# Moving part of the second tile's weighted sums from VectorE to TensorE

### What does this kernel compute?

```python
def _attn_pool(x, mask, w_a, b_a, w_b):
    score = jnp.exp((x @ w_a + b_a) @ w_b)
    score = jnp.where(mask == 0, PAD, score)
    p = jax.nn.softmax(score, axis=1)
    return jnp.einsum('bne,bn->be', x, p[..., 0])
mask = jnp.sign(jnp.sum(jnp.abs(x), axis=2))[..., None]
q1 = _attn_pool(x, mask, w1, b1, w2)          # x: 1024 x 50 x 300
q2 = _attn_pool(x, mask, w3, b3, w4)
h = jnp.concatenate([q1, q2], axis=1) @ w5 + b5
f6 = h @ w6 + b6
cross = h[:, iu] * h[:, ju] * g               # 44,850 pairs
f7 = cross @ w7 + b7
out8 = jnp.concatenate([f6, f7], axis=1) @ w8 + b8
z = jnp.einsum('bu,bku->bk', out8, label_embedding)   # 200 label rows a sample
# z and dense_ctx then go through the small top network (512, 256, 1)
```

### Which lines change?

TensorE takes the weighted sums of fields 0 to 19 of the second tile (`t == 1`) for both heads: 40 matmuls of a 128x128 diagonal with 128x300 rows, one for each chunk position of eight consecutive units, added up in two banks of `acc`. ScalarE writes the 40 diagonals, starting one unit ahead, into ten places instead of five. VectorE makes the sums of the other 30 fields and adds TensorE's part once in `pooled`. The plan has four `wsums` items fewer for this tile, so that what follows them in VectorE's order, and the transfers that wait for it, can be placed earlier. ScalarE's fill of the buffer that holds the diagonals waits until they are used.

```diff
-DIAGS = 5
+DIAGS = 10
+PE_FIELDS = 20
+PE1 = 2 * PE_FIELDS
+DVE1 = 2 * FIELDS - PE1
...
     rest = [item for t in range(1, TILES) for item in
-            [("mask", t, 0), ("normalise", t, 0)] + [("wsums", t, h) for h in range(HALVES)] + [("pooled", t, 0)]]
+            [("mask", t, 0), ("normalise", t, 0)] + [("wsums", t, h) for h in range(PE_FIELDS // FG if t == 1 else 0, HALVES)]
+            + [("pooled", t, 0)]]
...
+NORMALISED = next(u for u in range(TOTAL) if ("normalise", 1, 0) in ITEMS[u])
+DIAG_TICK = (NORMALISED + 2) * FINE
+PE_TICK = DIAG_TICK + FINE
+assert PE_TICK + PE1 <= (PART_AT[2] - 5) * FINE
...
-                    sp.wait_ge(wsum_done, wsums_before(1) + 2 * SLAB * (n + 1))
+                    fields = SLAB * (n + 1)
+                    sp.wait_ge(diag_used, sum(PE0) + 2 * min(fields, PE_FIELDS))
+                    if fields > PE_FIELDS:
+                        sp.wait_ge(wsum_done, wsums_before(1) + 2 * (fields - PE_FIELDS))
...
-                        pool.wait_ge(wsum_done, wsums_before(t - 1) + 2 * FG * (n // FG + 1))
+                        pool.wait_ge(wsum_done, wsums_before(t - 1) + 2 * FG * (n // FG + 1) - PE1 * (t == 2))
...
             def weigh(t, k, n, head, part):
+                if t == 1:
+                    k -= PE1
...
                 dve.wait_ge(pe_step, Q_TURNED[t - 1])
+                if t == 1:
+                    dve.wait_ge(diag_used, sum(PE0) + PE1)
+                    dve.tensor_tensor(qa[:, 0], qa[:, 0], acc[:, 1:3, 0:EMB], ALU.add).then_inc(first_sums, 1)
+                    dve.wait_ge(first_sums, 6)
...
+            def weigh_by_pe(i):
+                n, head = i // 2, i % 2
+                k = sum(PE0) + i
+                pe.wait_ge(diag_ready, k + 1)
+                pe.matmul(acc[:, 1 + head, 0:EMB], diag[:, k % DIAGS, :], row_of(1, n),
+                          start=i < 2, stop=i >= PE1 - 2).then_inc(diag_used, 1)
...
                     if m == 0 and u + 2 < TOTAL:
                         turn_coarse(u + 2)
+                    if 0 <= u * FINE + m - PE_TICK < PE1:
+                        weigh_by_pe(u * FINE + m - PE_TICK)
...
+                if part_count(u) == PLACES - 1:
+                    act.wait_ge(diag_used, sum(PE0) + PE1)
...
+            def diag_for_pe(i):
+
+                if i == 0:
+                    act.wait_ge(chain, CHAIN0 + CHAIN)
+                n, head = i // 2, i % 2
+                k = sum(PE0) + i
+                act.wait_ge(diag_used, k - DIAGS + 1)
+                act.activation(diag[:, k % DIAGS, :], ident[:], ACT.Copy,
+                               scale=ex[:, head, n:n + 1]).then_inc(diag_ready, 1)
...
                     tick = u * FINE + m
+                    if 0 <= tick - DIAG_TICK < PE1:
+                        diag_for_pe(tick - DIAG_TICK)
```

More of the change, by code:

```diff
@@ L147, in wsums_before @@
 def wsums_before(t):
-    return sum(DVE0) + (t - 1) * 2 * FIELDS if t else 0
+    return (0, sum(DVE0))[t] if t < 2 else sum(DVE0) + DVE1 + (t - 2) * 2 * FIELDS
 COST = {"dots": 40, "wsums": 45, "slab": 32, "mask": 15, "normalise": 8, "pooled": 9}
```

### What did one profiled run look like?

One profiled execution on the slowest core, in us unless ns is written; L12 is line 12 of the kernel. 1 busy time (PEld: TensorE's weight loads), 2 busy tenths in 40 slices (PEclk: granted clock), 3 DMA queues, 4 the chain that ended last, 5 costly groups with the idle time before them and its releaser, 6 DMA issues.

```text
span 1862.2 us, 26051 instructions
## 1 busy us (share of the span) xinstructions
PE 1691.6 (91%) x7084; PEld 1248.9 (67%) x7084; DVE 1675.0 (90%) x5836; ACT 1032.3 (55%) x3233; POOL 556.9 (30%) x413
## 2 busy tenths in 40 slices
PE   2788899999999999999999999999997999997841
PEld 1555567777777777777777677777775777775531
DVE  5898979989999889999999999899997888967785
ACT  3776684584456644466654674455753545454534
POOL 7774706828300034400077018500000000000053
PEclk8889999999999999999999999999998999999975
DMA  8378955757987689989768766998749999989985
GB/s 277 105 269 293 340 198 189 236 171 265 387 325 292 241 325 351 345 337 338 288 231 325 279 251 207 383 380 323 254 150 382 412 378 374 397 336 419 419 354 239
DMA packets 97949, 561.70 MB, mean 302 GB/s; under 512 B 16591, under 2 KB 16837, under 8 KB 72205
## 3 DMA queue, kind: packets, MB, share of 16 engines
q1 hardware_dynamic: 78525, 498.39, 70.1%
q0 software_dynamic: 19264, 61.64, 10.5%
q10 hardware_dynamic: 16, 0.00, 0.0%
HBM read 559.98 MB, written 0.00 MB: 301 GB/s over the span
## 4 chain that ended last, share of the span: by engine, by line
PE 46%; DVE 30%; DMA 10%; POOL 6%; issue 5%; ACT 2%; SPq 0%; DVEq 0%; ACTq 0%; POOLq 0%
PE acc L988 40%; DVE junk L609 13%; DVE qa L651 9%; DMA w_sb<-in_w 7%; DVE prod L763 7%; POOL x L555 4%; DMA lab<-in_labels 2%; PE coarse L838 2%; POOL lab L555 2%; PE misc L910 1%; PE acc L903 1%; ACT heads L1108 1%; PE acc L885 1%; PE acc L888 1%; ACT x L1118 1%
## 5 line engine op out<-in xcount | busy, mean ns | idle before, releaser
L988 PE MATMUL acc<-w_sb,prod 128*128 128x300 f32 (+2 forms) x5648 | 1528.1, 421 | 62.5 <-DMA w_sb<-in_w 39.3
L988 PEld LDWEIGHTS acc<-w_sb,prod 128*128 128x128 f32 (+2 forms) x5648 | 1042.5, 192 | 410.1 <-DMA w_sb<-in_w 50.4
L1211 ACT ACTIVATE prod<-prod,g_all 128x256 f32<-128x256 f32 (+4 forms) x1615 | 687.0, 470 | 492.0 <-DVE prod L763 490.0
L555 POOL DMA_INDIRECT x<-in_tbl,ids_sb x376 | 483.8, 1287 | 673.4 <-DVE qa L651 565.1
L763 DVE TENSOR_TENSOR prod<-fine,coarse 128x1280 f32<-128x1280 f32 (+4 forms) x325 | 426.4, 1317 | 91.5 <-PE coarse L838 89.2
L609 DVE SCALAR_TENSOR_TENSOR junk<-lab,out 128x300 f32<-128x300 f32 x1056 | 426.3, 479 | 22.0 <-DMA lab<-in_labels 21.7
L609 DVE SCALAR_TENSOR_TENSOR junk<-x,score_u 128x300 f32<-128x300 f32 x752 | 305.0, 484 | 20.2 <-DMA x<-in_tbl,ids_sb 20.2
L651 DVE SCALAR_TENSOR_TENSOR qa<-x,ex,qa 128x300 f32<-128x300 f32 x628 | 283.5, 535 | 0.0
L586 POOL TENSOR_TENSOR x<-x,out 128x2400 f32<-128x2400 f32 x6 | 31.5, 5264 | 600.1 <-ACT out L1083 591.2
L1108 ACT ACTIVATE heads<-x 128x300 f32<-128x300 f32 x376 | 152.8, 406 | 26.6 <-DMA x<-in_tbl,ids_sb 24.6
L609 DVE SCALAR_TENSOR_TENSOR junk<-x,out 128x300 f32<-128x300 f32 x344 | 137.7, 470 | 0.0
(11 more groups left out here) (113 smaller groups left out, 626.8 us busy)
## 6 DMA issues: line engine op xcount, KB each, us to landing
w_sb<-in_w SPq DMA_DIRECT2D x320, 750.0 KB, 6.4
lab<-in_labels SPq DMA_DIRECT2D x140, 1200.0 KB, 7.8
x<-in_labels SPq DMA_DIRECT2D x60, 1200.0 KB, 8.9
x<-in_tbl,ids_sb POOLq DMA_INDIRECT x376, 5.5
w_sb<-in_w SPq DMA_DIRECT2D x5, 450.0 KB, 4.1
prod<-in_v_i SPq DMA_DIRECT2D x1, 710.0 KB, 4.8
prod<-in_v_j SPq DMA_DIRECT2D x1, 710.0 KB, 7.0
w_sb<-in_w SPq DMA_DIRECT2D x1, 703.1 KB
```

What stands on the lines that cost most here:

```text
L555: pool.indirect_dma_start(out=row_of(t, n), out_offset=None, in_=tables[n], in_offset=bass.IndirectOffsetOnAxis(ap=ids_sb[:, t, n:n + 1], ...
L988: last = pe.matmul(acc[:, t % 3, 0:EMB], prod[0:rows, u % RING, m, t % 2 * P:(t % 2 + 1) * P], w7_sb[0:rows, u % W7_RING, m * EMB:(m + 1) ...
L1211: act.activation(chunk, chunk, ACT.Copy, scale=g_all[0:rows, pair:pair + 1]).then_inc(chunk_ready, 1)
```

### How long did it take before?

| | before |
|---|---|
| median of 3 runs | 1861.33 us (1859.58 to 1862.35) |
| profiled execution's own time | 1863.96 us |
| its span in the profile | 1862.2 us |
| TensorE matmuls busy | 1691.6 us (91%) |
| VectorE busy | 1675.0 us (90%) |
| ScalarE busy | 1032.3 us (55%) |
| GpSimd busy | 556.9 us (30%) |
| mean granted TensorE clock | 0.963 of full speed |
| chain that ended last | PE 46%, DVE 30%, DMA 10%, POOL 6%, issue 5%, ACT 2% |

### What happened to the run time?

Slower: a run takes 1.0% more time than it did.

The changed kernel takes 1879.58 us, median of 6 runs (1878.08 to 1881.79); the kernel before took 1861.54 us beside it (1859.44 to 1862.64). The ratio is 1.0101, 95% interval 1.0088 to 1.0114: slower by 18 us. The forecast was slower by 8 us, 1869 us, with a range of 1858 to 1878 us.

The account below looks back on a forecast made before the run. In the first tile's solo units VectorE was taken to lead at 2.94 us a unit, TensorE close behind and later at 99%. The terms +18 - 1.5 - 6 - 2 gave +8 us: 1869 us, range 1858 to 1878.

Parts of the forecast that it names:

- +18 us for 40 matmuls on TensorE: First tile's solo units: 20.2 us of matmuls on nearly full TensorE lengthen eight units from 2.94 to about 5.2 us, +18 us.
- -1.5 us in the units behind them: The eight or so units after those with the matmuls: VectorE no longer leads there, about -1.5 us.
- -6 us of a wait for w7: Wait beginning at 216.57 us: shortened as third tile's gathers and first label slabs move into the slowed stretch, -6 us.
- -2 us later: Later in the kernel: VectorE's relief finds little to shorten, TensorE being at 99% in 400 to 800 us, perhaps -2 us.
- VectorE's relief of 15.6 us: First tile's solo units: VectorE loses 40 sums of 0.39 us, 15.6 us in all, and gains one addition.
- the slowed stretch: First tile's solo units, about 160 to 250 us, where eight units were to take about 5.2 us each.

### Why the forecast had the way right and the size wrong

The forecast was slower by 8 us, as a sum: +18 us for 40 matmuls on TensorE, -1.5 us in the units behind them, -6 us of a wait for w7, -2 us later. The kernel became slower by 18 us.

- **The main cause is the matmuls' own time on a TensorE that had hardly any room.** With the order of all other work kept as it was, the kernel took 1877.1 us with the 40 matmuls and 1860.4 us without them: 16.8 us less (17.6 us, if each is taken against the kernel before timed beside it), for 40 matmuls of 0.505 us, 20.2 us in all; without them, 20 of the 50 fields are missing from the second tile's sums. In the eight units that hold them the trace shows +18.6 us; +18 was forecast, and from 170 to 211 us TensorE has no gap. This step was right. These units took 2.87 us each before, led by VectorE (2.94 us where it set the pace), but TensorE needed 2.65 us of each, so it had 0.2 us of room for 2.53 us of new work.
- **VectorE's relief of 15.6 us gained nothing that can be seen where it was made.** The forecast counted no gain there. Without the matmuls, with ScalarE's diagonals and with the old order, 1860.4 us is the time of the kernel before (ratio 0.9993, interval 0.9983 to 1.0002). The forecast held, but that run does not give the worth of the relief alone: in those eight units ScalarE, with the diagonals, was then busy for all of 23.30 us (14.71 us before) and VectorE for 15.63 us.
- **The wait for w7 went, as forecast, but the slowed stretch was not needed for it.** Units 36 to 38 became 6.8 us shorter; -6 was the term. TensorE's wait for w7 there was 5.7 us before, and none in the changed kernel. The forecast had the third tile's gathers and the first label slabs move into the slowed stretch. With the matmuls left out and those slabs put back to their old place, these units were 6.8 us shorter all the same, so the earlier gathers were enough. (With the old order, too, they were 2.5 to 3.3 us shorter.) The early slabs did harm once the matmuls were left out: 8.4 us (1870.7 us against 1862.3 us with the slabs put back). So the matmuls' cost and that of the moved transfers do not simply add.
- **The step that the units behind the matmuls become shorter failed.** The term was -1.5 us, as VectorE would no longer lead there; the trace shows +3.8 us in units 26 to 36, and VectorE busy for 43.23 of the 44 us behind the matmuls (36.01 us before). With the weighted sums gone, the plan put the next tile's scores into these units, and with them row sums of absolute values on ScalarE, 0.54 us for each field, beside its scaling of the running unit. Both stand in the chain of waits there. With the old order these units kept their length (-0.4 us); with the moved order but neither the matmuls nor the early slabs they still lost 2.7 us. So the moved order is shown as the cause; that it is by these two kinds of work is read from the chain, and no run took them out.
- **The step that failed most is one that the sum did not have: the far end of the loads.** "Later" was taken as VectorE's relief alone, at -2 us. Units 38 to 308 did become 5.0 us shorter. But the plan is one list for the whole kernel: four items fewer for the second tile moved label slabs forward against w7 up to the last tile, and two more slabs stood ahead of the last unit of w7. The last tile's solo units run with the DMA engines full (419 GB/s), and units 308 to 324 took 62 us in place of 55. With the loads of slabs 171 to 181 put back behind the units of w7 where they had been, the changed kernel took 1872.2 us in place of 1879.6 us: 7.4 us, most of the distance between the forecast and the result. Moving only the last two of these slabs gave 4.2 us (3.4 us, each against the kernel before timed beside it), so the places of the others count too.

Summed over the trace: +18.6 +3.8 -6.8 -5.0 +7.0 +0.1 = +17.7 us from unit 18 to the end; the changed kernel reached unit 18 by 1.2 us earlier, and its profile is 16.5 us longer. What stays open: why the moved order gives back some 5 us in units 38 to 308, where the forecast had 2. All profiles with the moved order show it (-5.0 to -7.0 us) and those with the old order do not (-1.3 and +0.6 us), but no run isolated which item does it.

### What carries over to other kernels?

Before work is moved from the engine that leads to one that is close behind it, subtract the second engine's time from the first's in the units where the work will stand: here that room was 0.2 us a unit, and 2.53 us went in. Where a program lays out loads and items from one list, compare the list to its last entry, as an early item can change what stands ahead of a stream in a stretch that is bound by transfers, over a millisecond later. And take the moved work out twice, with the old order and with the new, as the moved work can hide a wait that the new order has made, and look at which engine leads without it: here it was ScalarE, with the diagonals.

### What did the runs show of the hardware that was not expected?

How late a unit of w7 lands behind the same three label slabs differed by a factor of two: 20.40 us after its issue with the slabs issued within 1.65 us and gathers under way, 14.5 us with the gathers over, and 9.5 us with the slabs spread over more than 5 us and the gathers just over; 6.6 us is the median of all units in the changed kernel. The float32 matmuls with a diagonal cost as much as any other of that shape, 0.505 us for 128x128 with 128x300, and changing between two banks and two kinds of data at every matmul opened no gap in 41 us.
